# Layer 0 of a four-layer kernel: Toeplitz loads cut to four trapezoid pieces, and GpSimd's first 32 row scatters sent without waiting for landing

## The diff under test

The first four Toeplitz operands are loaded whole, zeros included. The loads of the later twelve steps, into the same four buffers, are each cut into four pieces of 32 partitions, of which piece b has only the first 256 - 32b lags; the zeros behind them stay from the first load. A later load then counts 64 on its semaphore instead of 16. GpSimd's wait for the landing of each group of four scatters of the first half is taken out.

```diff
--- before.py
+++ after.py
@@ -346,7 +346,13 @@
 
             def toeplitz(step):
                 a, m = step
-                sp.dma_start(toe[m].unsqueeze(1), lagged[sl(a * TW + m, 1)].rearrange("s p c t -> p s c t")).then_inc(t_in[m], 16)
+                if not isinstance(a, int):
+                    for b in range(4):
+                        sp.dma_start(toe[m][32 * b:32 * b + 32, :, 0:SEQ - 32 * b].unsqueeze(1),
+                                     lagged[sl(a * TW + m, 1), 32 * b:32 * b + 32, :, 0:SEQ - 32 * b].rearrange("s p c t -> p s c t")
+                                     ).then_inc(t_in[m], 16)
+                else:
+                    sp.dma_start(toe[m].unsqueeze(1), lagged[sl(a * TW + m, 1)].rearrange("s p c t -> p s c t")).then_inc(t_in[m], 16)
 
             def store_y(s, m):
                 sp.wait_ge(y_copied, s + 3)
@@ -481,8 +487,6 @@
                 for t in range(first_tile, first_tile + TPC):
                     pool.indirect_dma_start(rows_in, bass.IndirectOffsetOnAxis(ap=slot[:, n, t:t + 1], axis=0),
                                             z[:, t, :], None).then_inc(rows_sent[quarter], 16)
-                if not half:
-                    pool.wait_ge(rows_sent[quarter], (n * QT2 + first_tile % QT2 + TPC) * 16)
 
             def send_outs(quad):
                 a, r = quad
@@ -741,7 +745,7 @@
             def convolve(step):
                 a, w = step
                 m = w % 2
-                pe.wait_ge(t_in[w], a * 16 + 16)
+                pe.wait_ge(t_in[w], a * 64 + 16)
                 pe.wait_ge(u_taken, a * (2 * TW) + w * 2 + 2)
                 pe.wait_ge(y_copied, a * TW + w + 1)
                 for c in range(CH):
```

## What the kernel has to compute

```python
x = L0_attn_x                                    # (16, 256, 128)
xn = _layernorm(x, axis=-1)
x = x + _L0_attn_ref(xn, ...) + _L0_ffn_ref(xn, ...)

# _L0_attn_ref, after its own layer norm:
def step(h, u):
    h = dA * h + dB * u[..., None]
    y = jnp.einsum('dn,bdn->bd', C_param, h) + D_param * u
    return (h, y)
_, ys = jax.lax.scan(step, h0, jnp.swapaxes(xn, 0, 1))
y = jnp.einsum('btd,ed->bte', y, W_out) + b_out

# _L0_ffn_ref: top 2 of 8 experts, and a shared one
out = _swiglu(xf, sWg, sWu, sWd)
for e in range(NUM_EXPERTS):
    out = out + w[:, e:e + 1] * _swiglu(xf, Wg[e], Wu[e], Wd[e])
```

## Where the time went without the edit

| | us |
|---|---|
| time, median of 3 executions | 1348.24 (1347.75 to 1349.67) |
| profiled execution, its own time | 1342.42 |
| its span in the trace | 1340.7 |
| TensorE busy (matmuls), share of the span | 1115.5 (83%) |
| VectorE busy | 807.1 (60%) |
| ScalarE busy | 621.7 (46%) |
| GpSimd busy | 383.9 (29%) |
| mean granted TensorE clock, share of full speed | 0.908 |

### One profiled run, no edit

The page is one execution under the profiler, slowest core; times in us unless marked ns, Lnnn a source line. Parts: engine busy times, 40 slices in busy tenths (PEclk is TensorE's granted clock), DMA queues, the critical chain, the costliest instruction groups (busy, mean ns, idle before and its releaser), DMA issues. The chain is left out here.

```text
span 1340.7 us, 28290 instructions
## 1 busy us (share of the span) xinstructions
PE 1115.5 (83%) x9308; PEld 663.5 (49%) x9309; DVE 807.1 (60%) x1536; ACT 621.7 (46%) x1106; POOL 383.9 (29%) x508
## 2 busy tenths in 40 slices
PE   5586665887784999997978999999987699999596
PEld 2353554776451555553653555555544255555342
DVE  8732121433364888873777666666665588886344
ACT  5521221333251566664326566655544266666354
POOL 2256055444304444444303000000000144444102
PEclk9689766999995999998979999999988599999788
DMA  9589522432381233224200000000016132231002
GB/s 299 172 267 279 147 71 73 119 112 85 82 278 44 85 95 94 80 72 127 68 0 1 0 0 0 0 0 0 0 63 228 56 97 83 86 91 56 0 0 63
DMA packets 166127, 116.47 MB, mean 87 GB/s; under 512 B 15764, under 2 KB 158878, under 8 KB 166066
## 3 DMA queue, kind: packets, MB, share of 16 engines
q1 hardware_dynamic: 161458, 106.76, 26.5%
q0 software_dynamic: 4608, 8.93, 1.9%
HBM read 72.85 MB, written 39.65 MB: 84 GB/s over the span
## 5 line engine op out<-in xcount | busy, mean ns | idle before, releaser
L1652 DVE TENSOR_REDUCE at_mx<-banks 128x12 f32<-128x1536 f32 x128 | 225.1, 1759 | 82.9 <-PE banks L1520 80.2
L1636 ACT ACTIVATE at_p<-banks 128x512 f32<-128x512 f32 x384 | 213.9, 592 | 79.9 <-PE banks L1529 79.3
L1484 POOL TENSOR_SCALAR_AFFINE_SELECT at_p<-at_p 128x512 f32<-128x512 f32 x256 | 162.7, 637 | 252.3 <-ACT at_p L1636 248.9
L1529 PE MATMUL banks<-at_qbl,at_kst 128*128 128x512 f16 x384 | 129.9, 391 | 16.8 <-ACT at_p L1636 15.1
L493 POOL DMA_INDIRECT expert_outs<-ex_x_lo,rows_back_to x80 | 80.6, 1007 | 111.7 <-ACT ex_x_lo L613 82.1
L1074 DVE TENSOR_TENSOR ex_h_sb<-ex_sg,banks 128x512 f32<-128x512 f32 x56 | 38.1, 686 | 121.7 <-remote 57.4
L1475 POOL COPY at_va<-v_all 128x256 f32 (+1 forms) x32 | 12.8, 399 | 312.1 <-PEq L1503 312.1
L1916 PE MATMUL banks<-f_h_hi,w_hi_h 128*128 128x512 f16 x256 | 97.0, 379 | 0.0
L1917 PE MATMUL banks<-f_h_lo,w_hi_h 128*128 128x512 f16 x256 | 97.0, 379 | 0.0
L1918 PE MATMUL banks<-f_h_hi,w_lo_h 128*128 128x512 f16 x256 | 97.0, 379 | 0.0
L1539 PE MATMUL banks<-at_p,at_va 128*32 128x256 f32 x1024 | 85.4, 394 | 7.1 <-POOL at_p L1484 2.2
(11 more groups left out here) (408 smaller groups left out, 2376.2 us busy)
## 6 DMA issues: line engine op xcount, KB each, us to landing
xnT<-kernel_padded SPq DMA_DIRECT2D x8, 1024.0 KB
at_qst<-at_q_stacked SPq DMA_DIRECT2D x32, 256.0 KB, 2.9
at_ksc<-at_k_stacked SPq DMA_DIRECT2D x32, 256.0 KB, 3.2
at_kst<-at_k_stacked SPq DMA_DIRECT2D x32, 256.0 KB, 2.7
at_qbl<-at_q_stacked SPq DMA_DIRECT2D x128, 64.0 KB, 1.9
expert_rows<-ex_h_sb SPq DMA_DIRECT2D x1, 5760.0 KB, 18.4
gate_up_then_rows<-expert_rows SPq DMA_DIRECT2D x20, 260.0 KB
ssm_powers<-kernel_padded SPq DMA_DIRECT2D x4, 1024.0 KB
```

Source lines behind the costliest of these rows:

```text
L1484: pool.affine_select(out=blk, in_=blk, compare_op=ALU.is_ge, fill=0.0, base=0, pattern=[[0, 4], [1, P]], channel_multiplier=-1).then_inc(p ...
L1529: pe.matmul(o, kst[m][:, g, kt * P:kt * P + P], qbl[m][:, g, :, qt * P:qt * P + P], start=True, stop=True).then_inc(t_mm, 1)
L1636: act.activation(dst, k.ps[:, T_B[(g * 3 + n) % 2], :].rearrange("p (j q) -> p j q", j=4), ACT.Exp, scale=scale).then_inc(p_ready, 1)
L1652: dve.tensor_reduce(mx[:, :, g * 4:g * 4 + 4].rearrange("p n j -> p j n"), k.ps[:, 0:4, 0:3 * P].rearrange("p j (n t) -> p j n t", t=P), A ...
```

## Measured

Run time went up by 1.7%.

The changed kernel takes 1369.97 us (median of 8, 1366.58 to 1374.40), the kernel before beside it 1347.99 us (median of 8, 1337.94 to 1350.44): a ratio of 1.0173, 95% interval 1.0146 to 1.0199, or 22 us more. The profiled execution took 1372.97 us with a span of 1371.0 us.

What follows compares the result with a forecast made beforehand. The prediction took TensorE's stream to bound the kernel where the change acts. Starving of 30 to 48 us less 16 returned made +25 (rounded up), less 3 for smaller loads: about +22 us, 1370 us, range 1328 to 1386.

Steps and rivals of the forecast that it cites:

- The first loop was to lose 30 to 48 us: First convolution loop, 55 to 115 us: unbroken scatters starve TensorE, 60 us at a half to four fifths lost.
- the reading that groups of four with waits show no starving at all: Profile before: only the unbroken scatters, 117.6 to 137.5 us, go with starved TensorE; groups of four with pauses show none.
- The 16 us that the old run of scatters cost in the second loop: Unbroken scatters, 117.6 to 137.5 us, cost TensorE about 16 us in 20; the change was to give that back.
- The cut loads were to give 3 us: Toeplitz loads: some 2.4 MB less, 10 us of transfer, mostly hidden; 3 us of gain in the convolution tail.
- GpSimd's own 24 us of waiting: Waits taken away cost GpSimd 17.7 + 6.3 us, off TensorE's path; rows are needed only when the routed blocks begin.
- The path to the other side: Starving belongs to second convolution loop: early scatters give back 16 us, loads 3, time 1329 us; faster given 0.26.

## Review

### Why the prediction was right, and which of its terms were off

**The main cause.** Without the waits GpSimd sends 48 scatters at one per 1.26 us, and while that run lasts TensorE, VectorE and ScalarE get hardly any instructions started: TensorE runs 7 matmuls from 100 to 110 us, where it runs 105 in 10 us once the scatters have ended. With the waits alone taken out the kernel lost 1.85% (1364.76 us against 1339.64 beside it, interval of the ratio 1.0139 to 1.0232), the full loss of the change, 1.0173. With the waits left out but a fill of about 0.7 us behind each scatter, one scatter per 2.0 us, the loss was gone: 1.0012 (0.9981 to 1.0043). With fills of 3 us behind each four scatters it was gone too: 1.0021 (0.9992 to 1.0051). The rate of the scatters over such a run is thus the cause, and not the landing, the load of GpSimd, or the cut loads. The number of scatters under way goes with the rate: with a bound of eight on it for the first 32 scatters, which held nothing up, the loss stayed (1.0220, 1.0178 to 1.0263), and a smaller number at the same rate was not tried.

**Step by step.** The forecast was 1370 us, and the median 1369.97. The mechanism and the direction were right; that the figure was met so closely is luck, as two of the terms were off and the traces, in which the terms are measured, differ by 30 us and not by the 22 of the medians.

- The first loop was to lose 30 to 48 us while the scatters run. By the traces it lost 42.7 us: the second convolution loop starts at 154.1 us instead of 111.4. Right, though the starved stretch runs from 64.9 to 120 us, not from 55 to 115, and has a lapse from 85 to 92 us.
- The loss was told from the reading that groups of four with waits show no starving at all. That is nearly so: before the change TensorE has no "issue" gap from 44 to 111 us, and 1.1 us of them from 113 to 115 us, behind the start of a group at 108.9 us.
- The 16 us that the old run of scatters cost in the second loop were to come back. The loop became 13.1 us shorter. With that run broken up by waits, in the kernel before, the time fell by 7.4 us (1332.21 us, ratio 0.9945, 0.9917 to 0.9972). This term was too large: behind the starved time stood waits for DMA. From the start of this loop to the routed blocks ScalarE waits 20.6 us for the stores of the convolution after the change, against 7.5 before, and TensorE 10.2 us for ScalarE's copies, against 3.2.
- The cut loads were to give 3 us. With the pieces alone the kernel took 1340.26 us against 1339.64, ratio 1.0010 (0.9984 to 1.0035): nothing. The step reckoned by bytes at the rate of a stretch; the packets stayed as many (161,458 and 162,034), and the time that they took did not fall (355 and 358 us for each of the sixteen engines on average).
- GpSimd's own 24 us of waiting were to be worth nothing in themselves. Right: the scatters ended 21 us earlier, and the routed blocks, which need the rows, started 30 us later.
- The path to the other side, that the starving is a trait of the second convolution loop, fell: the starving moved to the first loop with the scatters.

**How the starving looks.** The timeline of the changed kernel, with the last scatters and the end of the starving (PEld is TensorE's weight load):

```profile
101.95 0.69 DVE L1078 TENSOR_TENSOR ex_h_sb<-ex_sg,banks 128x512 f32<-128x512 f32 x1 [4.56 <-remote]
...
105.47 0.60 ACT L569 ACTIVATE ex_sg<-banks 128x512 f32<-128x512 f32 x1 [6.48 <-remote]
...
111.80 0.69 DVE L1078 TENSOR_TENSOR ex_h_sb<-ex_sg,banks 128x512 f32<-128x512 f32 x1 [9.17 <-remote]
...
115.27 0.95 POOL L488 DMA_INDIRECT expert_rows<-xn_tok,slot  x1 [0.31 <-issue]
115.33 0.37 PE L737 MATMUL banks<-w_Wd,ex_h_sb 128*128 128x128 f32 x1 [2.46 <-issue]
116.02 0.29 PEld L737 LDWEIGHTS banks<-w_Wd,ex_h_sb 128*128 128x128 f32 x1 [1.12 <-issue]
116.74 0.37 PE L737 MATMUL banks<-w_Wd,ex_h_sb 128*128 128x128 f32 x1 [1.05 <-issue]
117.44 0.29 PEld L737 LDWEIGHTS banks<-w_Wd,ex_h_sb 128*128 128x128 f32 x1 [1.14 <-issue]
118.14 0.37 PE L737 MATMUL banks<-w_Wd,ex_h_sb 128*128 128x128 f32 x1 [1.03 <-issue]
...
120.24 1.01 PE L737 MATMUL banks<-w_Wd,ex_h_sb 128*128 128x128 f32 x4 [0.33 <-issue]
```

TensorE starts one instruction per 0.70 us, weight load and matmul in turn, and picks up its pace 4 us after the last scatter. ScalarE and VectorE creep too: the second VectorE product shown starts 5.7 us after the ScalarE result it reads (105.47 + 0.60 to 111.80), and the matmuls it reads had ended at 92 us. An "issue" or "remote" behind which no engine and no DMA stands is here the sign that the engine's own instructions are late.

The same picture stands further on in both kernels. Before the change GpSimd sends 16 scatters on end from 169.4 to 190.2 us, of rows and of expert outputs, and TensorE runs 13 matmuls in 10 us, with the DMA engines 17% busy:

```profile
180.00:190.00 10.00, 3.05 (x13) 1.11 (x13) 0.00 (x0) 0.60 (x1) 7.59 (x8) 0.50 0.17 56
```

TensorE's "issue" gaps from 172 to 226 us, over this run and the next, are 23.5 us. What a slower pace would give there was not tried.

**The lapse from 85 to 92 us** fits the same cause the other way round. From 80.9 to 85.4 us VectorE ran two operations of 2.28 us each, the scatter beside them took 2.08 us instead of 0.96, and the next one began 4.2 us after it; from 85.2 us TensorE's matmuls then followed each other without a gap for 7 us. The Trainium skill, "DMA: Bandwidth & Descriptors", section "SWDGE vs HWDGE vs iDMA", says that GpSimd writes the descriptors of its DMAs into rings in SBUF, from which VectorE locks it out while it runs in a 2-port perf mode. No row here shows VectorE's two operations in that mode, so why the scatter slowed stays open.

**What stays open** is what the scatters take from the other engines. DMA bandwidth it is not (25% of the engines' time from 100 to 110 us, with seven matmuls). The Trainium skill, "Runtime: NRT & Kernel Launch", section "Instruction fetch mechanics", says that an engine's instructions come by DMA in blocks of 256. By that, a late block would be one long gap in many instructions, and the trace has a gap at nearly each of TensorE's instructions from 93 to 120 us. The same section of the Trainium skill has a stall behind a taken branch whose target lies outside the blocks at hand. That does not fit the start, as the gaps begin at 64.9 us, within the loop's first pass. Whether it is the writing of descriptors, their reading, or something else was not tried.

### What to carry to other kernels

A wait that only holds back an engine off the path can be what keeps that engine from slowing the others: before taking one out, look in the trace for a place where the engine already runs unhindered, and at what the others do there. Here 20 us of such a run stood in the trace before and gave the loss to be expected. Where a producer is early anyway, pace it, by waits or by fills. And a load with fewer bytes in as many packets need not take less DMA time: here it did not, though loads with fewer packets were not tried.

### What was not expected of the hardware

- Indirect DMAs from GpSimd at one per 1.26 us hold TensorE to one instruction per 0.70 us and delay ScalarE and VectorE by several us; at one per 2.0 us TensorE has no "issue" gap from 50 to 122 us.
- The effect lags, by different amounts. Its first gap stands 3.9 us into the run of the kernel before (117.6 to 121.5 us), 13.6 us into the first run of the changed kernel (51.3 to 64.9 us), and 1.4 us after scatters at one per 2.0 us turned to one per 1.26 us (120.3 to 121.7 us). It ends 3 to 4 us after the last scatter (137.5 to 140.4 us before the change, 116.2 to 120.2 us after).
- Toeplitz loads with rows cut from 1024 to between 640 and 1024 bytes saved no DMA time: the queue's packets took 355 us for each engine on average before and 358 with the cut loads, where 2.2% fewer bytes (2.35 of 106.76 MB) would have been 8 us less by bytes.
